# Pairwise sums on GpSimd, an indirect gather of pixels and merged small steps in a two-layer vision tower

**Profile.** One profiled execution on the slowest core, in us unless ns is written; L12 is line 12 of the kernel. 1 busy time (PEld: TensorE's weight loads), 2 busy tenths in 40 slices (PEclk: granted clock), 3 DMA queues, 4 the chain that ended last, 5 costly groups with the idle time before them and its releaser, 6 DMA issues.

```text
span 7111.5 us, 124142 instructions
## 1 busy us (share of the span) xinstructions
PE 6477.3 (91%) x38872; PEld 4981.1 (70%) x38872; DVE 5767.8 (81%) x8375; ACT 5507.8 (77%) x9795; POOL 5007.9 (70%) x2788
## 2 busy tenths in 40 slices
PE   5899999999999999999999999999999999999986
PEld 4666777776777766777676777767777667777764
DVE  4788888788888888888888888888888888888873
ACT  4888788788787787788787887887887777887871
POOL 2767677677777776777676777776777677777772
PEclk8999999999999999999999999999999999999997
DMA  2111111111111111111111111111111111111110
GB/s 63 47 50 49 48 59 59 52 55 50 50 55 61 54 54 47 54 54 59 55 53 50 53 56 59 54 49 49 57 57 54 55 49 48 59 57 54 55 53 20
DMA packets 152776, 376.12 MB, mean 53 GB/s; under 512 B 35648, under 2 KB 52032, under 8 KB 151824
## 3 DMA queue, kind: packets, MB, share of 16 engines
q1 hardware_dynamic: 152048, 367.24, 15.6%
HBM read 351.98 MB, written 15.20 MB: 52 GB/s over the span
## 4 chain that ended last, share of the span: by engine, by line
PE 40%; ACT 17%; issue 16%; POOL 15%; DVE 10%; DMA 1%; DVEq 0%; POOLq 0%; ACTq 0%; SPq 0%
POOL h L1356 10%; PE D L683 8%; PE y L698 8%; PE T L557 6%; ACT sT L931 5%; ACT decay L920 5%; DVE h L1237 4%; PE T L635 4%; PE T L545 3%; PE T L592 2%; DVE T L1035 2%; DVE T L1190 1%; PE T L613 1%; POOL rstd L1299 1%; POOL xs L1308 1%
## 5 line engine op out<-in xcount | busy, mean ns | idle before, releaser
L1356 POOL TENSOR_TENSOR h<-h,c_rep 128x1024 f32<-128x1024 f32 x1536 | 3622.4, 2369 | 1445.3 <-DVE h L1237 1441.8
L1237 DVE TENSOR_TENSOR_SCAN h<-decay,D 128x512 f32<-128x512 f32 x3072 | 3636.4, 1209 | 764.7 <-PE D L683 644.8
L920 ACT ACTIVATE decay<-delta,w 128x510 f32<-128x510 f32 x3072 | 2186.4, 712 | 391.6 <-DVE h L1237 377.1
L931 ACT ACTIVATE sT<-duT,Bt 128x384 f32<-128x384 f32 x4096 | 2372.0, 603 | 14.7 <-PE D L683 14.6
L683 PE MATMUL D<-w,sT 128*128 128x128 f32 x12288 | 1916.1, 280 | 192.7 <-DVE h L1237 125.9
L698 PEld LDWEIGHTS y<-w,h 128*128 128x128 f32 x12288 | 1509.2, 144 | 656.2 <-issue 544.5
L698 PE MATMUL y<-w,h 128*128 128x128 f32 x12288 | 1903.4, 278 | 59.7 <-POOL h L1356 59.4
L683 PEld LDWEIGHTS D<-w,sT 128*128 128x128 f32 x12288 | 1449.7, 144 | 306.7 <-DVE h L1237 198.1
L557 PE MATMUL T<-xeT,w 96*128 96x512 f32 x2304 | 1112.8, 610 | 6.0 <-DVE hid L1151 4.6
L557 PEld LDWEIGHTS T<-xeT,w 96*128 96x128 f32 x2304 | 411.7, 198 | 326.8 <-issue 315.7
L1327 POOL TENSOR_TENSOR hid<-hid,crep 128x512 f32<-128x512 f32 x256 | 332.3, 1298 | 213.0 <-DMA crep<-cw_dram 156.8
(11 more groups left out here) (164 smaller groups left out, 6877.5 us busy)
## 6 DMA issues: line engine op xcount, KB each, us to landing
c_rep<-c_dram SPq DMA_DIRECT2D x512, 512.0 KB, 3.7
crep<-cw_dram SPq DMA_DIRECT2D x256, 256.0 KB, 3.5
result<-xe SPq DMA_DIRECT2D x32, 384.0 KB, 2.8
S<-in_x SPq DMA_DIRECT2D x32, 294.0 KB, 4.6
w<-in_p SPq DMA_DIRECT2D x1, 3000.0 KB, 11.4
w<-in_p SPq DMA_DIRECT2D x1, 2745.0 KB, 23.3
c_dram<-rows SPq DMA_DIRECT2D x32, 64.0 KB, 3.7
h<-in_fold SPq DMA_DIRECT2D x1, 672.0 KB, 24.9
```

The source lines that it names most:

```text
L920: f(halves(decay[:, a % NA, :])[:, :, 1:], halves(delta[:, U.parity, c, :])[:, :, 1:], ACT.Exp, scale=a_neg[:, c, n:n + 1]).then_inc(decay ...
L931: last = f(sT[:, n % NS, k, :], duT[:, U.parity, k, :], ACT.Copy, scale=Bt[:, U.parity, k, n:n + 1])
L1237: v.tensor_tensor_scan(h[:, b % NX, s, :], decay[:, a % NA, :], D[a % ND][:, :], 0.0, ALU.mult, ALU.add).then_inc(scanned.sem, 1)
L1356: g_.tensor_tensor(h[:, b % NX], h[:, b % NX], row, ALU.mult).then_inc(weighted.sem, 1)
```

**Timings so far.**

| | us |
|---|---|
| median of three runs | 7109.11 (7108.37 to 7117.36) |
| span of the profiled execution | 7111.5 |
| TensorE busy (matmul) | 6477.3 (91%) |
| VectorE busy | 5767.8 (81%) |
| ScalarE busy | 5507.8 (77%) |
| GpSimd busy | 5007.9 (70%) |
| HBM traffic over the span | 52 GB/s |

**Reference program.**

```python
g = x[:, :, curve[:, 1], curve[:, 0]]              # 64 x 3 x 256 pixels of 112 x 112
x0 = einsum('bcn,ec->bne', g, proj_w) + proj_b     # 256 tokens x 192
xn = ln(x0) * ln_g + ln_b
xc, z = split(xn @ Win.T, 2)                       # 384 channels each
xc = silu(causal_conv7(xc))
xp = xc @ Wx.T
Bm, Cm, delta = xp[..., :32], xp[..., 32:64], softplus(xp[..., 64:])
h[t] = exp(delta[t] * A) * h[t-1] + (delta * xc)[t] * Bm[t]    # per channel and state
y = sum_over_states(h * Cm) + xc * D
x1 = 2 * x0 + (y * silu(z)) @ Wout.T               # mixer's and layer's residual
x1 = ln(x1)
x2 = ln(x1 + x1 @ sign(ffn_w).T)                   # layer 0 ends
# layer 1: its mixer has a pre-norm of its own, a 4-tap convolution and one 16-state scan
x3 = ln(x2 + mixer1(ln(x2) * g1 + b1))
out = ln(x3 + moe(x3))                             # 8 experts, 2 routed, 1 shared
```

**Patch.**

- Chunk 0 of two neighbouring states (steps a and a + 3) is added on GpSimd after the weighing; TensorE skips the first of the two and adds only the sum. The signal `summed` counts fewer sums, and a scan that overwrites a first of a pair also waits for `paired`.
- Pixels: the host lays x out as 12544 pixels x 192 image channels. In the setup two indirect DMAs fetch the 256 pixels for all images, TensorE transposes them, and they go to DRAM as rows. A unit loads 2 x 3 rows of 256; the projection is one product over 4 rows (three channels and a row of ones for the bias), evacuated by ScalarE. The one-hot tables, the column masks and the bias add on VectorE are gone.
- B and C come from one product with 64 rows out; B is then transposed in four 32-row tiles, where it had twelve products of its own.
- Norm 2 and the pre-norm behind it share mean and variance: the second factor is computed from the first variance on GpSimd, one subtraction serves both, and one round of statistics on VectorE is gone.
- `AT` and `BANK` are laid out anew.

```diff
+PRE = (0,)
-    "POOL": {"rstd0": 106, "mul5": 204, "norm1": 109, "mul6": 209, "rstd1": 116, "norm2": 117, "rstd2": 121,
...
+    "POOL": {"rstd0": 110, "norm1": 110, "rstd1": 121, "prenorm": 121, "rstd_pre": -64, "mul5": 225, "mul6": 230,
...
+def first_of_pair(a):
+    return a % CI in PRE and a // CI % 2 == 0
+
+def second_of_pair(a):
+    return a % CI in PRE and a // CI % 2 == 1
+
+def sums(a):
+    return a - count(first_of_pair, a)
+
+def joins(a):
+    return count(second_of_pair, a)
...
# TensorE, add_up
-                if s == 0:
+                if first_of_pair(a):
+                    return
+                if second_of_pair(a):
+                    pe.wait_ge(*paired.of(U, joins(a + 1)))
+                elif s == 0 or first_of_pair(a - 1):
                     pe.wait_ge(*weighted.of(U, b + 1))
...
# GpSimd, weigh
                 g_.tensor_tensor(h[:, b % NX], h[:, b % NX], row, ALU.mult).then_inc(weighted.sem, 1)
+                for s in range(NG):
+                    a = NG * b + s
+                    if second_of_pair(a):
+                        mine, other = h[:, b % NX, s, :], h[:, (a - CI) // NG % NX, (a - CI) % NG, :]
+                        pool.wait_ge(*weighted.of(U, b + 1))
+                        g_.tensor_tensor(mine, mine, other, ALU.add).then_inc(paired.sem, 1)
...
# VectorE, scan
-                    dve.wait_ge(*summed.of(U, NG * (b + 1 - NX)))
+                    dve.wait_ge(*summed.of(U, sums(NG * (b + 1 - NX))))
+                    for k in range(NG * (b - NX), NG * (b + 1 - NX)):
+                        if first_of_pair(k):
+                            dve.wait_ge(*paired.of(U, joins(k + CI + 1)))
...
# tokens: TensorE, ScalarE, GpSimd's setup
-                    token_major(bank, i, lambda k: [(masked[:, ch, tok(k)], pw[:, ch, :]) for ch in range(CH)], embed_pe)
+                    mine = slice(32 * i, 32 * i + CH + 1)
+                    token_major(bank, i, lambda k: [(tokc[mine, tok(k % 2)], pw[mine, :])], embed_pe)
...
+                    f(h0[:, W.parity, 2 * i:2 * i + 2, :], two(BANK[f"embed{i}"]), ACT.Copy).then_inc(embed_act.sem, 1)
...
+                for t in range(L // 128):
+                    g_.indirect_dma_start(picked[:, t, :], None, pixels, bass.IndirectOffsetOnAxis(ap=at_pixel[:, t:t + 1], axis=0)
+                                          ).then_inc(picked_in, 16)
...
# B and C
-                        last = mm(T[bank][0:DS, :], wx_bc[:, c, DS:], xc[:, c, :], start=(c == 0), stop=(c == CI - 1))
+                        last = mm(T[bank][0:2 * DS, :], wx_bc[:, c, :], xc[:, c, :], start=(c == 0), stop=(c == CI - 1))
...
-                        for c in range(CI):
-                            last = mm(T[bank][:, k * DS:(k + 1) * DS], xc[:, c, tok(k)], wx_bc[:, c, 0:DS],
-                                      start=(c == 0), stop=(c == CI - 1))
+                        last = mm(T[bank][:, k * DS:(k + 1) * DS], b_rows[:, tok(k)], ident[0:DS, 0:DS], start=True, stop=True)
...
# one variance, two norms
+            def rstd_twice(V):
+                once, both, var = rstd[:, 0, :], rstd[:, 1, :], mv[:, :, 1]
...
+                g_.tensor_tensor(once, var, eps, ALU.add).then_inc(post_rstd.sem, 1)
+                g_.tensor_tensor(both, once, eps, ALU.mult).then_inc(post_rstd.sem, 1)
+                g_.tensor_tensor(both, both, var, ALU.add).then_inc(post_rstd.sem, 1)
+                g_.tensor_tensor(both, both, half, ALU.pow).then_inc(post_rstd.sem, 1)
...
+            def prenorm(V):
+                g_.tensor_tensor(xs[:, :, :], xs[:, :, :], means((mv, rstd)), ALU.subtract).then_inc(post_norm.sem, 1)
+                g_.tensor_tensor(xn1[:, :, :], xs[:, :, :], factors((mv, rstd), 1), ALU.mult).then_inc(post_norm.sem, 1)
...
+            def norm2(V):
+                g_.tensor_tensor(rstd[:, 0, :], rstd[:, 0, :], half, ALU.pow).then_inc(post_rstd.sem, 1)
+                g_.tensor_tensor(xs[:, :, :], xs[:, :, :], factors((mv, rstd)), ALU.mult).then_inc(post_norm.sem, 1)
```

More of the change, by code:

```diff
@@ L68, with count @@
 AT = {
[35 rows of a table removed]
-}
-BANK = {"actT0": 2, "actT1": 2, "actT2": 1, "outproj0": 1, "outproj1": 2, "x1T0": 1, "x1T1": 1, "ffn0": 1,
[7 rows of a table removed]
-PLAN = {e: [[(name, a // SUBS) for name, a in at.items() if a % SUBS == j] for j in range(SUBS)] for e, at in AT.items()}
[35 rows of a table added]
+}
+BANK = {"actT0": 1, "actT1": 1, "actT2": 0, "outproj0": 1, "outproj1": 2, "x1T0": 0, "x1T1": 1, "ffn0": 0,
[7 rows of a table added]
+PLAN = {e: [[(name, a // SUBS) for name, a in at.items() if a % SUBS == j] for j in range(SUBS)] for e, at in AT.items()}
+def first_of_pair(a):
+    return a % CI in PRE and a // CI % 2 == 0
+def second_of_pair(a):
+    return a % CI in PRE and a // CI % 2 == 1
+def count(which, a):
+    per_unit = sum(which(k) for k in range(SUBS))
+    return sum(which(k) for k in range(a % SUBS)) + a // SUBS * per_unit
+def sums(a):
+    return a - count(first_of_pair, a)
+def joins(a):
+    return count(second_of_pair, a)
 class Unit:
@@ L125, in nth, with build @@
         return self.n * per_unit + k
-def build(nc, x, curve, p128, p96, fold, out, units=UNITS):
+def build(nc, pixels, curve, p128, p96, fold, out, units=UNITS):
     ctx = ExitStack()
@@ L180, in build @@
         gz = sb("gz", [128, 2, TILES, DI])
-        rows = sb("rows", [64, TOK])
-        c_rows, cw_rows = rows[0:DS, :], rows[DS:DS + E, :]
+        rows = sb("rows", [64 + E, TOK])
+        bc_rows, b_rows, c_rows, cw_rows = rows[0:64, :], rows[0:DS, :], rows[DS:2 * DS, :], rows[64:64 + E, :]
+        tok_dram = nc.dram_tensor("tok_dram", (IMAGES * CH, L), F32, kind="Internal").ap()
+        tokc = sb("tokc", [64, L])
+        curve_i = sb("curve_i", [128, L // 128, 2], I32)
+        at_pixel = sb("at_pixel", [128, L // 128], I32)
         c_dram = nc.dram_tensor("c_dram", (2, DS, TOK), F32, kind="Internal").ap()
@@ L258, in build @@
         loaded, setup_act, setup_dve, setup_pe = (sem(n) for n in ("loaded", "setup_act", "setup_dve", "setup_pe"))
-        img_in = Signal("img_in", 1, 16)
+        picked_in, picked_tp, picked_out, tokens_out = (sem(n) for n in ("picked_in", "picked_tp", "picked_out", "tokens_out"))
+        img_in = Signal("img_in", PAIR, 16)
         out_done = Signal("out_done", 1, 16)
@@ L274, in build @@
         weighted = Signal("weighted", BLOCKS)
-        summed = Signal("summed", SUBS)
+        paired = Signal("paired", joins(SUBS))
+        summed = Signal("summed", sums(SUBS))
         diag_in = Signal("diag_in", CI)
@@ L278, in build @@
         act_tp, act_out = Signal("act_tp", CI), Signal("act_out", CI)
-        post_stats = Signal("post_stats", 4 * 2 * TILES)
-        post_rstd = Signal("post_rstd", 4 * 2)
-        post_norm = Signal("post_norm", 4 * 2)
+        post_stats = Signal("post_stats", 3 * 2 * TILES)
+        post_rstd = Signal("post_rstd", 9)
+        post_norm = Signal("post_norm", 7)
         end_stats, end_rstd, end_norm = Signal("end_stats", 2 * TILES), Signal("end_rstd", 2), Signal("end_norm", 2)
@@ L356, in _ @@
             sp.dma_start(fold_sb, fold).then_inc(loaded, 16)
-            sp.dma_start(curve_i[:, :, :],
-                         curve.rearrange("(a c) n -> a c n", a=1).broadcast_to([SIDE, 2, L])).then_inc(loaded, 16)
+            sp.dma_start(curve_i[:, :, :], curve).then_inc(loaded, 16)
             def load_images(W):
                 if W.has_previous:
-                    sp.wait_ge(*log_dve.before(W))
-                sp.dma_start(img[:, :, :], x[bass.ds(W.n * (PAIR * CH), PAIR * CH), :, :].rearrange(
-                    "c h w -> h c w")).then_inc(img_in.sem, 16)
+                    sp.wait_ge(*embed_pe.before(W))
+                for i in range(PAIR):
+                    sp.dma_start(tokc[32 * i:32 * i + CH, :], tok_dram[bass.ds((W.n * PAIR + i) * CH, CH), :]).then_inc(img_in.sem, 16)
             def store(X):
@@ L410, in body @@
                     run_sides(PLAN["SP"], steps, role, j)
+            sp.wait_ge(picked_out, 2)
+            sp.dma_start(tok_dram[0:128, :], by_image[:, 0, :]).then_inc(tokens_out, 16)
+            sp.dma_start(tok_dram[128:IMAGES * CH, :], by_image[256 - IMAGES * CH:128, 1, :]).then_inc(tokens_out, 16)
+            sp.wait_ge(tokens_out, 2 * 16)
             run_units(sp, body)
@@ L560, in expert @@
                 return step
-            def gather(ch, bank):
-                def step(W):
-                    claim(bank, gather_dve, W, ch + 1)
-                    pe.wait_ge(*img_in.of(W))
-                    for b in range(PAIR):
-                        last = mm(T[bank][0:SIDE, b * L:(b + 1) * L], img[:, b * CH + ch, :], row_hot[:, :],
-                                  start=True, stop=True)
-                    last.then_inc(gather_pe.sem, 1)
-                return step
             def embed(i, bank):
                 def step(W):
-                    claim(bank, embed_dve, W, i + 1)
-                    pe.wait_ge(*gather_dve.of(W))
```

(123 more changed lines are left out.)

62 lines of the change are left out of this document (32 added, 30 removed), and 82 rows, old and new, of tables (AT, BANK).

**Outcome.**

| | before | after |
|---|---|---|
| median, us | 7112.61 (7 runs, 7101.22 to 7117.36) | 7136.35 (7 runs, 7132.22 to 7141.98) |
| TensorE busy | 6477.3 | 6160.8 |
| VectorE busy | 5767.8 | 6079.4 |
| ScalarE busy | 5507.8 | 5542.8 |
| GpSimd busy | 5007.9 | 5635.9 |

What follows compares the result with a forecast made beforehand. TensorE was taken to bound the kernel. 7109 us less 572 saved gives 6537; 160 us given back for engines waiting and the clock, and 15 for the setup, make 6700 us, range 6550 to 6900.

Steps and rivals of the forecast that it cites:

- Time taken off TensorE shows almost in full: Steady stretch, 300 to 3500 us: TensorE, busy 2968 of 3200 us, bounds the kernel until the other three engines stand level.
- Together 572 us, which leaves TensorE 5905 us busy: TensorE savings: summing 317 us, image gather 102, embedding 92, B's transposes instead of products 61.
- the 317 forecast for the summing: TensorE's transposing sums: one in six falls away because one of three chunks is summed in pairs first, 1903 / 6.
- Most of the additions fit in GpSimd's idle time: GpSimd: 512 additions of 1.275 us, 653 us, mostly fit in 1445 us of idle time ahead of the weighing.
- the way to a slower kernel: TensorE stands still for every join, GpSimd arriving last: 653 us on the path against 572 saved, 7190 us; slower 0.05.
- VectorE loses about 160 us: VectorE drops column masks, the embedding's bias add and one round of statistics, falling to some 5.6 ms busy.
- The clock: TensorE's clock already falls to 0.90 where it is busy only 40 of 51 us; one reason for giving back time.
- the 160 us of give-back: Added to the full-credit time: four engines at 5.5 to 5.9 ms wait for each other more often; TensorE's clock falls.
- The setup's 15 us: Setup: the new gather through DRAM costs perhaps 15 us once.

**Why the prediction was wrong.**

The forecast was 6700 us, 409 us faster; measured were 7136.35 us, 24 us slower than before. The single pieces of work were counted nearly right. What failed was the step from these pieces to TensorE's busy time, and above all the step from an engine's busy time to the kernel's time.

- **"Time taken off TensorE shows almost in full" failed.** It rested on TensorE being busy 91% of the span. With a sixth of its summing left out and nothing added, TensorE's busy time fell by 246 us and the kernel's by only 105 (7000.43 us). With the gather, the embedding, B and C and the norm thinned out, in the old order and without the pairwise additions, TensorE was 139 us less busy and the kernel only 41 us faster (7064.61 us). Another engine was almost as full in most stages: in steps 0 to 39 of a round of 96 steps TensorE was busy 81 of 84 us, but VectorE also 73 and ScalarE and GpSimd 66, so it had little room to run ahead of them. That this is why the relief was worth so little is read from these shares and was not tested by itself.
- **"Together 572 us, which leaves TensorE 5905 us busy" failed.** It was 6160.8 us busy, 317 us less than before. The four groups of instructions did lose 530 us of the 572 (263 of the 317 forecast for the summing). But the other groups grew by 98 us, and 115 us had been time in which two groups ran at once, so that taking one away freed nothing. The additions relieved TensorE least of all: of 82 us in the changed kernel and of 121 us in the old one, where 317 were forecast.
- **"Most of the additions fit in GpSimd's idle time" failed.** The additions come in an even beat, one in six steps, but its idle time does not: in one unit of the old kernel 39.3 of its 59.1 idle us lay in steps 40 to 79, and in steps 80 to 95 it was already busy 27.0 of 28.7. Put into the old kernel alone, the additions cost 238 us against the same kernel that leaves those terms out (7238.24 against 7000.43), more than the 105 us that TensorE's relief brings; in steps 80 to 95 GpSimd was then busy 31.65 of 31.98 us. In the changed kernel, taking them out gave 52 us back (7084.56). Their length was as forecast (660 us on GpSimd against 653). The forecast also named them as the way to a slower kernel, with a chance of 0.05, but by another path, TensorE standing still for every addition. In the changed kernel its summing waited 0.8 us for them in all. In the old kernel with the additions it waited 5.6 us for them, but 148 us for weighings, where it had waited 59: they made the weighings behind them late.
- **"VectorE loses about 160 us" held for the work and failed for the time, and nothing in the forecast looked for it.** The small parts alone took VectorE to 5636.6 us, 131 less; the whole change took it to 6079.4, 312 more. The new program order put short instructions whose operands all lie in SBUF next to weighings that had just been released and next to GpSimd's norms, and they stand still until GpSimd is done: 486 us over 13 groups. Moving such instructions by one step in the old kernel made it 316 us slower (7420.49 us); moving them, and two of GpSimd's norms, apart in the changed kernel took 273 us off VectorE and 78 us off the time (7057.98 us). By the Trainium skill, "SBUF — State Buffer", section "Who interferes with whom", a VectorE instruction with two inputs in SBUF and a GpSimd instruction that reads SBUF take the same port in turns, for a whole instruction. The trace agrees: such instructions ended 0.04 to 0.54 us behind a weighing of 2.4 us, and the big scan with one input in PSUM stayed at 1209 ns.
- **The clock** was given a part of the 160 us of give-back. The mean granted clock fell from 0.960 to 0.937, and TensorE's transposes into the scan, the same 12288, went from 1916 to 1983 us. With the small instructions moved away it was 0.953 and the kernel 78 us faster; without the additions it was 0.952 and the kernel 52 us faster. What the clock cost by itself, and what made it fall, was not isolated.
- **The setup's 15 us** were an estimate that no run showed. The two indirect transfers had been issued by 30 us, and the first scan started at 116.4 us, 13 us earlier than before (129.3). The sum of the forecast reaches 6697 us without this term and 6712 with it.

The main cause of the measured outcome: TensorE's relief was worth far less than its length (105 us for the summing left out, where 317 were forecast), and what it was worth is nearly cancelled by what the change costs elsewhere. The thinned-out small parts are worth 41 us, the new order costs 20 us of it, and the additions cost 52 us net of TensorE's relief; together 31 us slower, where 24 were measured (the parts were measured on different chips). GpSimd stands behind the cost of the additions with its own time, and behind a part of the order's with the instructions of VectorE that have to wait for it. By stages the change gained 12.0 us a unit in steps 0 to 39 and gave back 11.9 us in steps 40 to 79, where VectorE was busy 101.8 of 113.8 us in one unit, some 15 of them (486 / 32) standing still, and 1.3 us in steps 80 to 95.

Three things stay open. With 273 us of standing still removed, steps 40 to 79 shrank only from 114.1 to 110.4 us, against 102.2 before. That the new order makes them longer is shown (same work, two orders: 111.1 and 101.5). On average, in steps 48 to 63 VectorE is nearly full whether the small instructions are moved or not: 43.8 of 46.7 us with them moved, 43.7 of 46.0 without, and 37.4 of 40.2 in the kernel before. In steps 64 to 79 of the changed kernel no engine is full (43.0 us, TensorE busiest with 37.7; before they took 36.2), and which wait ends last there was not isolated. In step 57 of nearly every unit GpSimd waits 3.4 us for a load that is issued behind the store of the result; no run takes this wait away, so its cost is not known. And in the run with the small parts in the old order, the steps 0 to 7 at each of the 12 turns of the hardware loop took 21.3 us, against 13.9 in the units between (before: 16.5 and 13.9). That is 4.8 us more at each turn, so those parts may be worth up to some 60 us more than 41.

**What to carry to other kernels.**

In a kernel where four engines are 70 to 90% busy, the busiest one's share is no price list: measure what its relief is worth by leaving the work out (here 105 us for 246) before paying for the relief on another engine (here 660 us on GpSimd). Look at each stage of the round and ask which other engine is full there too. Do not take the sum of the groups' rows for the engine's busy time either: groups overlap, and others grow (here 530 us of rows left the engine 317 us less busy). And where GpSimd works in a beat, put VectorE's short instructions with all operands in SBUF where GpSimd is idle; one step in the order was worth 316 us of 7105.

**What the runs showed of the hardware.**

Beside a GpSimd instruction VectorE's SBUF-only instructions were not slowed in part, they stood still: one of 193 ns (128x32) took 2358 to 2374 ns beside a weighing of 2368 ns, in all units but one. GpSimd was held up as well, but less: 21 of its 512 additions took over 1.4 us instead of 1.27, all of them in step 70, where the router's comparisons run on VectorE. One took 1.56 us, as GpSimd's own row shows:

```profile
3667.25 1.56 POOL L1417 TENSOR_TENSOR h<-h 128x512 f32<-128x512 f32 x1
```

The Trainium skill warns in "Perfetto Trace Analysis", section "Optimizing Scalar/DVE Operations", that work given from VectorE to GpSimd might not help as both read SBUF through one port. Here the work came from TensorE. The traces agree that what GpSimd does can hold VectorE up, by 486 us over the whole change. For the additions they showed another price, GpSimd's own time: put into the old kernel alone, they raised VectorE's busy time by 26 us and the kernel's time by 134.

At a turn of the hardware loop TensorE stood still twice, for 2.91 and 3.93 us, with no wait that the profile shows, in the run of the small parts in the old order. The scan behind them waited 4.93 us for TensorE. TensorE's rows at the start of such a unit, and VectorE's:

```profile
3479.52 0.43 PE L701 MATMUL D<-w,sT 128*128 128x128 f32 x2 [2.91 <-issue]
3483.88 0.59 PE L701 MATMUL D<-w,sT 128*128 128x128 f32 x2 [3.93 <-issue]
```

```profile
3484.51 1.22 DVE L1259 TENSOR_TENSOR_SCAN h<-decay,D 128x512 f32<-128x512 f32 x1 [4.93 <-PE D L701]
```
